# Sorting the cells of a graph network from the last target tile to the first, with a ring of 64 gathered blocks

### Which function is being tuned?

```python
dst = (3125 * uniform(100000) ** 2.0).astype(int32)      # then sorted, src with it
h = relu(layernorm(x)); x = x + L0(h)                    # weights sigmoid(edge_weight), degrees
h = relu(layernorm(x)); x = x + L1(h)                    # per edge: (h @ W_rel[type])[src] * edge_weight1
h = relu(layernorm(x)); x = x + L2(h)                    # edge_weight, target src
h = relu(layernorm(x)); x = x + L3(h)                    # GCN and GAT with self loops
```

### Which lines change?

The sort key of an edge becomes `(24 - target tile) * 13 + source window` in the place of `target tile * 13 + source window`, so both passes see the target tiles from the last to the first. Padding edges get target -128, which gives the same last key as before. The output addresses of the second pass and the view of the sums of the first pass are turned round to match. The ring of gathered rows grows from 32 to 64 blocks: it takes over the memory of `wrel`, which is enlarged to 65 blocks and isn't read after `relation_tables`. Two scratch tensors of `prepare` move into `wrel` and `hT`. The four semaphores of the batches stay. One matmul, which put the identity into the first slot, goes away.

```diff
-RING = 4 * G
+RING = 8 * G
...
-        M["wrel"] = sb("wrel", [P, T // (4 * GZ) - 1, F], F32)
+        M["wrel"] = sb("wrel", [P, max(RING + 1, T // (4 * GZ) - 1), F], F32)
...
-        xc, sq = sb("xc", [P, NT, F], F32), sb("sq", [P, NT, F], F32)
+        xc, sq = M["wrel"][:, 0:NT, :], M["hT"]
...
-            link(nc.vector.scalar_tensor_tensor(edge[:, :, CELL], dbf[:, :], float(NW), sbf[:, :], ALU.mult, ALU.add))
+            link(nc.vector.tensor_scalar(key[:, :], dbf[:, :], -1.0, float(NT - 1), ALU.mult, ALU.add))
+            link(nc.vector.scalar_tensor_tensor(edge[:, :, CELL], key[:, :], float(NW), sbf[:, :], ALU.mult, ALU.add))
...
-            agg = sums[:, 0:NT * F].rearrange("p (t f) -> p t f", f=F)
+            agg = sums[:, 0:NT * F].rearrange("p (t f) -> p t f", f=F)[:, ::-1, :]
...
-        rows = sb("rows", [P, RING + 1, F], F32)
+        rows = M["wrel"]
+        AHEAD = RING // G
...
-                d, u = divmod(c, NW)
-                k = c % SLOTS
+                turn_no, u = divmod(c, NW)
+                d, k = NT - 1 - turn_no, c % SLOTS
...
-                if n >= NB:
+                if n >= AHEAD:
                     release = nc.values_load_multi_w_load_instructions(
-                        releases[0:1, n - NB + 1:n - NB + 2], engines=[mybir.EngineType.Pool], min_val=1 + LEAD,
+                        releases[0:1, n - AHEAD + 1:n - AHEAD + 2], engines=[mybir.EngineType.Pool], min_val=1 + LEAD,
                         max_val=T + LEAD)[1][0]
```

More of the change, by code:

```diff
@@ L29 @@
 FULL16 = FULL // 16 * 16
-PAD_SRC, PAD_DST = 0, NT * P
+PAD_SRC, PAD_DST = 0, -P
 KS = 4
@@ L171, in prepare @@
         sbf, dbf = sb("src_window", [P, EC], F32), sb("dst_tile", [P, EC], F32)
+        key = tf
         wb = sb("w_bf", [P, EC], BF16)
@@ L281, in _ @@
                     nc.vector.tensor_tensor(ohd[:, b, :, :], bcast(iota3[:, :, 0:NT], [P, G, NT]),
-                                            bcast(dbf[:, bass.ds(col, G)].unsqueeze(2), [P, G, NT]),
+                                            bcast(key[:, bass.ds(col, G)].unsqueeze(2), [P, G, NT]),
                                             ALU.is_equal).then_inc(hist_ready, 1)
@@ L700, in _ @@
             link(nc.vector.tensor_copy(chunk_i[:, :], chunk[:, :]))
-            link(nc.vector.tensor_scalar(tab[:, ROW, :], chunk_i[:, :], RING - 1, 6, ALU.bitwise_and, ALU.logical_shift_left))
+            link(nc.vector.tensor_scalar(tab[:, ROW, :], chunk_i[:, :], RING - 1, 5, ALU.bitwise_and, ALU.logical_shift_left))
             link(nc.vector.tensor_scalar(chunk_i[:, :], chunk_i[:, :], 3, None, ALU.arith_shift_right))
@@ L1049, in pass_one @@
         stage = sb("stage", [P, NB, G, NR], F32)
-        rows = sb("rows", [P, RING + 1, F], F32)
+        rows = M["wrel"]
+        AHEAD = RING // G
         BATCHES = DENSE // G
-        assert RING == NB * G
         od, os = sb("one_dst", [P, 4, 2, P], F32), sb("one_src", [P, 4, 2, W], F32)
@@ L1087, in _ @@
                 sp.dma_start(place(D["pen"]), halves(pen[:, k, :])).then_inc(written[k], 16)
-                sp.dma_start(D["raw"][c], cell[:, k, W:2 * W]).then_inc(written[k], 16)
+                sp.dma_start(D["raw"][d * NW + u], cell[:, k, W:2 * W]).then_inc(written[k], 16)
             for k in range(SLOTS):
@@ L1108, in _ @@
                 act.wait_ge(cells_out, 2 * c + 2)
-                next_d, next_u = divmod(c + SLOTS, NW)
+                next_d, next_u = NT - 1 - (c + SLOTS) // NW, (c + SLOTS) % NW
                 own = next_d % 2 * P
@@ L1118, in _ @@
                 if u == NW - 1:
-                    bank = banks[:, 512 * (d % 2):512 * (d % 2) + F]
+                    bank = banks[:, 512 * (turn_no % 2):512 * (turn_no % 2) + F]
                     act.wait_ge(summed, end)
                     nc.scalar.activation(agg[:, d * F:d * F + F], bank, ACT.Copy).then_inc(windows_out, 1)
-                    act.wait_ge(windows_out, 2 * d + 1)
+                    act.wait_ge(windows_out, 2 * turn_no + 1)
                     nc.scalar.activation(bank, M["zeros"][:, 0:F], ACT.Copy).then_inc(windows_out, 1)
@@ L1208, in _ @@
             ins.then_inc(summed, LEAD)
-            nc.tensor.matmul(banks[:, SUMS:SUMS + P], M["identb"][:, :], M["identb"][:, :], start=False, stop=True,
-                             skip_group_check=True)
             pe.wait_ge(tables_in, 96)
@@ L1238, in _ @@
                             nc.tensor.matmul(banks[:, bass.ds(sums[k], F)], weighted[:, j, k, 1, :],
-                                             rows_flat[:, bass.ds(at[k] * (F // 64), F)],
+                                             rows_flat[:, bass.ds(at[k] * (F // 32), F)],
                                              start=False, stop=True, skip_group_check=True).then_inc(summed, 1)
```

### Where does the old version spend its time?

One profiled execution on the slowest core, in us unless ns is written; L12 is line 12 of the kernel. 1 busy time (PEld: TensorE's weight loads), 2 busy tenths in 40 slices (PEclk: granted clock), 3 DMA queues, 4 the chain that ended last, 5 costly groups with the idle time before them and its releaser, 6 DMA issues. The chain is left out here.

```text
span 4323.1 us, 77693 instructions
## 1 busy us (share of the span) xinstructions
PE 3095.5 (72%) x21250; PEld 2487.7 (58%) x21254; DVE 3110.8 (72%) x10729; ACT 1228.6 (28%) x2498; POOL 2458.5 (57%) x2243
## 2 busy tenths in 40 slices
PE   3544445454367777775977888999999698968885
PEld 2222222222257777774436667777777598957775
DVE  9888888888456667667336678888888522289996
ACT  0000000000001111111320123456667200268888
POOL 1577777777536666663017777777775000038886
PEclk9655555556579999998988899999999799989998
DMA  2000000000162333331652234556666377744432
GB/s 82 3 3 3 3 3 3 3 3 3 45 64 70 70 69 70 69 70 37 274 224 70 78 103 127 142 166 172 182 185 188 115 254 242 233 149 144 160 120 67
DMA packets 469742, 439.62 MB, mean 102 GB/s; under 512 B 160668, under 2 KB 427508, under 8 KB 465391
## 3 DMA queue, kind: packets, MB, share of 16 engines
q1 hardware_dynamic: 403951, 349.89, 26.6%
q0 software_dynamic: 65536, 86.18, 8.8%
HBM read 265.51 MB, written 170.34 MB: 101 GB/s over the span
## 5 line engine op out<-in xcount | busy, mean ns | idle before, releaser
L1136 POOL DMA_INDIRECT p_rows<-nodes,index x784 | 817.3, 1042 | 506.4 <-DMA p_releases<-releases 237.3
L395 POOL DMA_INDIRECT records<-stage,pos x784 | 778.9, 994 | 359.6 <-issue 237.7
L1233 PE MATMUL p_banks<-p_one_src,p_weighted_dst 128*128 128x256 f32 x2240 | 736.2, 423 | 0.0
L503 PE MATMUL rank_ps<-oh_cell,rest 128*128 128x328 bf16 x784 | 349.2, 448 | 502.3 <-DVE lin L438 500.9
L837 POOL DMA_INDIRECT p_fetched<-nodes,p_index x480 | 478.6, 997 | 294.2 <-PE p_sums L952 172.7
L1838 POOL TENSOR_TENSOR hT<-hT,gat_cnt 128x1024 f32<-128x1024 f32 (+2 forms) x88 | 185.8, 2125 | 541.8 <-DVE hT L1733 541.8
L503 PEld LDWEIGHTS rank_ps<-oh_cell,rest 128*128 128x128 bf16 x784 | 103.6, 132 | 639.9 <-issue 572.2
L879 DVE TENSOR_SCALAR p_one_dst<-iota_f,p_stage 128x128 f32<-128x128 f32 x1120 | 301.1, 355 | 217.9 <-PE p_sums L952 217.9
L1160 DVE TENSOR_SCALAR p_one_dst<-iota_f,p_stage 128x128 f32<-128x128 f32 x1120 | 268.1, 284 | 250.7 <-POOLq L1142 89.4
L1238 PEld LDWEIGHTS p_banks<-p_rows,p_weighted_dst 128*128 128x128 f32 x2240 | 344.1, 199 | 128.9 <-issue 102.1
L1238 PE MATMUL p_banks<-p_rows,p_weighted_dst 128*128 x2240 | 364.2, 287 | 60.8 <-issue 59.9
(11 more groups left out here) (349 smaller groups left out, 5852.3 us busy)
## 6 DMA issues: line engine op xcount, KB each, us to landing
nodes<-rt_y SPq DMA_DIRECT2D x25, 2048.0 KB, 6.2
counts<-p_cell SPq DMA_DIRECT2D x325, 128.0 KB
raw<-p_cell SPq DMA_DIRECT2D x325, 128.0 KB
l_adj<-raw SPq DMA_DIRECT2D x13, 3200.0 KB, 12.3
gcn_cnt<-counts SPq DMA_DIRECT2D x12, 3200.0 KB, 11.8
gat_cnt<-counts SPq DMA_DIRECT2D x25, 1280.0 KB, 5.8
pen<-p_pen SPq DMA_DIRECT2D x325, 64.0 KB
p_srcs<-src_rows SPq DMA_DIRECT2D x160, 128.0 KB, 3.1
```

The lines of the kernel that those rows point to most:

```text
L395: nc.gpsimd.indirect_dma_start(D["records"][:, :], bass.IndirectOffsetOnAxis(ap=pos[b][:, k:k + 1], axis=0), stage[:, b, k, 0:NR], None).t ...
L503: nc.tensor.matmul(acc[k][:, :], M["rest"][0:P, 0:P], oh[:, (q - 1) % NG, k, :], start=False, stop=True, skip_group_check=True)
L1136: nc.gpsimd.indirect_dma_start(rows[:, k % RING, :], None, D["nodes1"][:, :], bass.IndirectOffsetOnAxis(ap=M["index"][:, k:k + 1], axis=0) ...
L1233: nc.tensor.matmul(banks[:, bass.ds(slots[k] + (SUMS + W), W)], weighted[:, j, k, 0, :], os[:, j, k, :], start=False, stop=True, skip_grou ...
```

### How long did it take before?

| what | value |
|---|---|
| time, median of 3 runs | 4325.66 us (4324.42 to 4330.91) |
| the profiled execution, its own time | 4324.81 us |
| its span | 4323.1 us |
| PE / DVE / POOL / ACT busy | 72% / 72% / 57% / 28% |
| indirect DMAs of the second pass (L1136) | 784, 817.3 us busy |
| matmuls of the second pass (L1230, L1233, L1238) | 2240 each |

### Faster or slower?

Run time went down by 1.1%.

The changed kernel takes 4280.71 us (median; 4277.13 to 4288.71) against 4328.10 us for the kernel before in the same comparison: a ratio of 0.9893, with a 95% interval of 0.9878 to 0.9907, or 47 us less. The forecast was 4245 us, with a range that ended at 4278.

A forecast was written before the change was run, and what follows sets the result against it. GpSimd's gathers bound the dense tiles, TensorE and the slots the sparse ones; turned round, GpSimd runs almost without pause for about 1045 us. -36 - 45 + 5 = -76, about 5 more by stores, so -81: 4245 us, range 4212 to 4278.

The forecast's parts named there:

- The two halves need each other: Second pass: sparse tiles first give GpSimd a lead of some 50 blocks, which a ring of 64 holds and 32 would not.
- The waits on the ring: Second pass, GpSimd's gathers: 36 of the 40.9 us it waits for room in the ring go.
- My sum of the lead: Sparse tiles: about 58 blocks needed in 100 us, 76 to 80 fetched, so some 50 blocks of lead in 350 us.
- The cells' stores: Strongest way to the other side: sparse cells' stores, DMA share 0.69, slow gathers, no lead arises; about 4340 us, slower 0.03.
- The tail: End of the second pass, after the last gather: shrinks from about 65 to 20 us, as last blocks are nearly one chunk each.
- The pace of TensorE: Second pass: at 112 chunks in 100 us TensorE needs 1000 us for all 1120, which fits below GpSimd.
- The 5 us that I took back: Second pass: 5 us added to the forecast because TensorE's 1000 us fits below GpSimd, but not by much.
- Fewer stores at the end: At the end: fewer stores save about 5 us more.

### Why was the prediction wrong: the way was right, the gain too large?

**The main cause.** The gain was forecast at 81 us and came out at 47, mostly because the waits of GpSimd for room in the ring were worth less than they looked. The second pass has two limits: in the dense tiles GpSimd's stream of 784 gathers sets the pace, in the sparse tiles the other engines' work on the chunks does: with half of the later gathers left out, the last dense stretch went from 83 to 111 chunks in 100 us, and the first sparse one only from 107 to 109. Each gather takes about 1.05 us, and the next one starts 0.3 us after it. What the change could win was the tail, which is the time from the start of the last gather to the first matmul with the loop weight (that matmul waits for all sums of the pass), and the real waits for room in the ring of gathered rows. It won the first: with the dense tiles last, the tail fell from 69.2 to 29.7 us. It won little of the second: the stream, from the start of the first gather to that of the last, only went from 1085.3 to 1077.2 us. Together that is 47.6 us in the traces, and 47 us in the measured medians (4328.10 to 4280.71 us).

**The two halves need each other: right, but the ring is not deep enough.** I said that the sparse tiles let GpSimd gain a lead which a ring of 64 blocks holds and one of 32 would not. With the order turned round but a ring of 32, the kernel took 4312.5 us: the tail was as short, and 34 us came back as a longer stream. With a ring of 64 in the old order it took 4324.6 us, no change: the stream of gathers was 40.5 us shorter, and TensorE and VectorE had 40.8 us more to work off behind it. So both halves are needed, but the ring of 64 held the lead only in part, as the next step shows. No run had a deeper ring.

**The waits on the ring: the step that failed.** I took 40.9 us of waits for TensorE, as the trace listed them before, and expected 36 of them to go, which would leave a stream of about 1045 us. Three things were wrong with this.

- Of the 40.9 us, which are 36 waits, about 0.3 us each is the time that lies between any two gathers (215.4 us in 705 times for those that waited for nothing else). That is 11 us, so only 30 us were real waits. Without these, and with the gathers as long as they were (817.3 us in sum, and 783 gaps of 0.306 us), the stream would be about 1056 us and not 1045. (The ring of 64 in the old order did come to 1044.8 us, but there the gathers took 807.3 us in sum.)
- The waits did not all go: 26.1 us in 43 waits stayed, some 13 us beyond the 0.3 us each. My sum of the lead was wrong. I put 76 to 80 gathers in 100 us against 58 blocks used and called it some 50 blocks in 350 us, but 18 to 22 blocks in 100 us make 63 to 77; and as places come free 8 at a time, GpSimd can be stopped at 57 blocks ahead. In the trace the ring was first full about 330 us after the first gather, as GpSimd's timeline shows (start, duration, and in brackets the idle time before and what ended it):

```profile
2569.41 0.95 POOL L1138 DMA_INDIRECT wrel<-nodes,index  x1 [0.31 <-issue]
2575.90 1.05 POOL L1138 DMA_INDIRECT wrel<-nodes,index  x1 [5.54 <-PE p_banks L1238]
```

  The waits that are longer than the gap lie between 2500 and 2900 us, here as total, times and longest from 2500 to 2700 us:

```profile
POOL wrel L1138 <- PE p_banks L1238: 12.5, 9, 5.5
```

  and from 2700 to 2900 us:

```profile
POOL wrel L1138 <- PE p_banks L1238: 6.3, 10, 3.5
```

- The gathers became 8.2 us slower in sum, 825.5 us against 817.3; I had left their length as it was. More of them started just behind a multiplication of VectorE, 184 against 131, which goes with a gather of 1.23 us in the place of 0.95 (the last section has the figures). The cells' stores, which I had named as the way to a slower stream, did not keep the lead from arising: the ring was full at a DMA share of 0.67.

**The tail: right in kind, 5 us too much.** I expected it to fall from 65 to 20 us, by 45; it fell by 39.5, to 29.7. The rows of a batch are used only when all of its 8 gathers have landed, so the work on the last batch lies behind the last gather, and with it the chunks without edges that fill up the 1,120: 784 blocks cut at 324 borders of cells make at most 1,108. VectorE's timeline at that point (the last gather starts at 3321.08 and takes 0.95 us):

```profile
3319.27 0.68 DVE L1168 TENSOR_TENSOR p_weighted_dst<-p_one_dst,p_stage 128x512 f32<-128x512 f32 x1
3325.44 0.48 DVE L1162 TENSOR_SCALAR p_one_dst<-iota_f,p_stage 128x128 f32<-128x128 f32 x2 [5.50 <-POOLq L1144]
```

It waits 5.5 us for the landing of the last rows, which GpSimd reports in L1144, and then builds the one-hot matrices of 12 more pairs, 24 chunks, at some 1.5 us a pair; the multiplication of L1168 is done once for a pair:

```profile
3325.00:3351.00 26.00, 8.27 (x12) 0.93 0.07 19
```

At least 12 of the 24 chunks have no edges, so an estimate is that 9 us of the tail (6 pairs at 1.5 us) are spent on nothing; no run left them out. The Trainium skill says in "Perfetto Trace Analysis", section "DMA Instruction — SWDGE (GPSIMD)", that the profiled end of such a DMA is when its descriptors are written and not when the data has moved; the trace agrees, with 3.4 us from the end of the last gather (3322.03) to the first work on its rows (3325.44).

**The pace of TensorE: a rate read from the best stretch.** I took 112 chunks in 100 us (six matmul records are a chunk) from one stretch and got 1000 us for all 1120 chunks, which made the gathers look like the only limit by some 45 us. The pace was 105 to 110 until 3200 us; at 107 the 1120 chunks need 1047 us, as long as the stream that I had forecast. With half of the later gathers left out the whole pass took 1056 us, so the next limit lies only 50 us below the 1107 us of the changed kernel (stream and tail together). The 5 us that I took back for this can't be read apart from the rest. The matmuls themselves are not that limit: with one count matmul of a chunk's four left out the kernel took 4275.9 us, within the uncertainty of the changed kernel. What sets the pace of the sparse tiles stays open.

**Fewer stores at the end.** I had 5 us for this. From the first loop-weight matmul to the end of the span, the kernel before took 925.8 us (4323.1 less 3397.3) and the changed one 930.5 us (4281.3 less 3350.8): nothing was won there. (With 1.1 us by which the first gather starts later, these 4.7 us are why the spans of the two traces differ by 41.8 us and the passes by 47.6.) The same difference is between 927.7 and 933.0 us in the four other runs, so the 5 us the other way are no more than the traces differ.

In the sum, -36 for the waits came out as -8, -45 for the tail as -40, and the -5 for the stores as nothing; the forecast of 81 us less became 47. The waits are 28 of the 34 us that are missing.

### What carries over to other kernels?

When two engines limit two stretches of one pass, put the stretch that fills the queue first and the one that drains it last, and give the queue the depth of the lead; here the order alone won 14 us, the depth alone nothing, and both 47 us. Before pricing the waits of a stream, take off the gap that each of its instructions has anyway, and set the stream without waits (count times duration and gap) beside its length: that difference, 30 us here, and the tail behind its last instruction are what a reordering can win as long as the instructions keep their length, and here their sum moved between 807 and 826 us. Sum up the lead from the two rates before choosing the depth of the queue.

### What did the runs show of the hardware that was not expected?

- The engine that is busiest need not be the one that sets the pace: in the changed kernel TensorE showed 92% busy from 2300 to 2400 us at 107 chunks in 100 us, and 85% at the same 107 chunks with one of the four matmuls of each chunk left out.
- Gathers of the same size come mainly in two lengths, about 0.95 and 1.22 us, next to each other in GpSimd's timeline of the changed kernel:

```profile
2554.22 1.23 POOL L1138 DMA_INDIRECT wrel<-nodes,index  x1 [0.30 <-issue]
2555.76 0.95 POOL L1138 DMA_INDIRECT wrel<-nodes,index  x1 [0.30 <-issue]
...
2558.27 1.22 POOL L1138 DMA_INDIRECT wrel<-nodes,index  x1 [0.30 <-issue]
```

  VectorE's timeline has a multiplication of L1168 that starts 0.27 us before the first of the two long ones, and one that starts 0.28 us before the second:

```profile
2553.95 0.67 DVE L1168 TENSOR_TENSOR p_weighted_dst<-p_one_dst,p_stage 128x512 f32<-128x512 f32 x1
...
2557.99 0.67 DVE L1168 TENSOR_TENSOR p_weighted_dst<-p_one_dst,p_stage 128x512 f32<-128x512 f32 x1
```

  Put side by side over the whole pass, the two timelines point to that multiplication, and not to the stores. The 184 gathers that started 0.24 to 0.29 us after one took 1.21 us or more, 1.23 in the mean. The 181 beside which none ran took 0.95 to 0.96 us, and so did the 47 of these before 2500 us, while the DMA engines had a share of 0.54 to 0.74. In the kernel before, 131 and 209 gathers are in these two groups, with the same lengths, and in none of the six traces does a gather take more than 1.15 us without such a multiplication beside it. Over the pass, the gathers' 825.5 us lie about 80 above 784 times 0.95; how much of that would come back without the multiplications was not tried.
- The gathers bind although the DMA engines are far from full: at the dense end GpSimd issues 77 gathers in 100 us at a DMA share of 0.27. The gathers fill 76.8 of these 100 us, and the gaps of 0.30 us between them the rest. The Trainium skill says in "Perfetto Trace Analysis", section "What "DMA-bound" means", that the sequencer of the issuing engine can be the limit, with its track full of DMA instructions. The trace agrees, if the 0.30 us behind each of the 77 gathers are counted with them.
